# Reordering TensorE and ScalarE up to the first attention scores in a deformable-attention kernel

## The chip, the cores and the metric

The kernel runs on one core of a Trainium2 chip. The metric is device time in microseconds (us), from start to end of one execution; lower is better. All data is float32. Where the text says fp32r, a matrix operand is stored in a reduced form of float32 that TensorE takes in one pass instead of two.

## The reference, cut to what matters

The input x has 4 images of 16 x 16 tokens with 128 channels. Two layers follow each other; the change touches the first one, up to its scores.

```python
x_ln = layernorm(x, ln_g, ln_b)                   # read as a [b, c, h, w] image by reshape
q = x_flat @ wq + bq
o = gelu(depthwise_conv7x7(q, stride=2) + dw_b)   # 8 x 8 per image
offsets = pointwise_conv(o)                       # 2 numbers for each of 64 positions
grid = reference_points + tanh(offsets)
interp = bilinear_sample(x, grid)                 # 64 sampled rows per image: the keys
k = v = interp @ wv + bv
qh, kh, vh = heads(q @ mq_w + mq_b), heads(k @ mk_w + mk_b), heads(v @ mv_w + mv_b)
att = softmax(qh @ kh.T) @ vh                     # 8 heads, 256 queries, 64 keys per image
z = att @ mo_w + mo_b + x
x1 = gelu(layernorm(z) @ mlp_w + mlp_b) + z
```

The second layer takes a two-dimensional Hartley transform of x1 over the image columns and channels, applies a small two-layer network per frequency with a soft threshold, transforms back, and adds x1.

## The kernel before, in words

Each engine has its own hand-written program and they meet at semaphores. A token tile is 128 tokens; there are 8 tiles, two to an image ("batch" in the code). PSUM is 8 banks of 512 float32 columns, named `ps_s` (two, scores and before that the q image), `ps_t` (two), `ps_av`, `ps_out` and `ps_mix` (two). `warm(bank, n)` issues n dummy 128 x 128 products of ones whose result nobody reads. A float32 product of up to 512 columns is two matmul records in the trace, with a weight load each; an fp32r one is one record. The helper `mm` has line 810 and `part` (a quarter of the array's columns) line 821, so most TensorE rows carry one of these two lines.

**Up to the convolution.** SyncE loads x in four DMAs (one per batch), then the late weights, the constants and x by channels. VectorE (DVE) takes the statistics of each batch, GpSimd (POOL) raises the variance to the power -1/2, and the tiles are normalised into `xn`: even tiles by DVE (`normalise`, L606), odd ones by ScalarE (ACT, L446). TensorE (PE) starts with six dummies, a column sum of wq, a broadcast of three rows (`rr`) over the partitions, and four more dummies (L830). Then it forms the q image: two groups of four tiles, each tile 32 records at L821, waiting for that tile's `xn`. The products of weights follow (`fw`, L843 to L852: query weights fused into `wqq`, key weights into `wvk`, value weights into `wvv`, the centered mlp weight), then the depthwise convolution (L857): 16 shifts by 4 phases of diagonal weights. The diagonals come from `tap_chunk`: two chunks by POOL (L362), two by DVE (L641). The convolution also waits for DVE's `qp` (L634), which is the q image with its normalisation completed.

**From the convolution to the scores.** Before, PE issues in this order: the bias product of the output projection (L877); the query product of batches 0 and 1 (`queries(0)`, from `xl`, the affine-completed tiles); two dummies; the offset products (L887), which wait for ACT's gelu `og`; `queries(1)`; a bias product (L892); one dummy; the sampling (L899), which is a product of the interpolation weights `wt` with x, over all batches, in two halves i = 0 and 1; the products of G = moT x mlp and the row beside it (L905); the key product over all batches, twice into two banks (L910); the value product V (L914); a dummy; and `scores_q(0)`. There, ACT runs gelu, two tanh (`th`, L474), three absolute values (`absd`, L479), the conversions of queries 2 and 3 (`qh`, `qhr`, L485), the copy of G (L489), the load of the Exp table, and the key bias `ksb`. DVE converts queries 0 and 1 (L662) before the grid arithmetic `dist` (L667), `hat`, `wt` (L675); then it copies the sampled keys to `it` (L683) and doubles them (L685), and spreads batch 0's keys over 8 head blocks as `kbr` (rounded) and `kbd` (L711). A later batch's `kbd` is POOL's, its `kbr` ACT's.

**The attention loop.** `scores_q(b)` is queries by keys, from which DVE takes row maxima (`row_max`, L696); `scores_k(b, a)` is the transposed product that goes to the exponential, with low-order corrections `qlo` and `klo` computed by POOL (L391) for batches 1 to 3. `turn_max` transposes the maxima, ACT copies them to `mxt`, `shift` subtracts them in the PSUM bank, and ACT's `exp(b)` makes the probabilities. `residual(b)` adds x to the projected output; it waits for `xcl`, which POOL computes from `xc` and ACT's `xch` (L553).

Of the kernel before, what the change touches and what calls it, by code (L numbers as in the profile page):

```python
# [32 lines left out]
ALU = mybir.AluOpType  # L33
# [5 lines left out]
B, H, W, C = 4, 16, 16, 128  # L39
# [129 lines left out]
def build(nc, x_tok, x_chan, early, taps, late, rows, const, pick, out):  # L169
    with ExitStack() as ctx:  # L170
# [3 lines left out]
        def sem(name):  # L174
            return ctx.enter_context(nc.semaphore(name))
# [98 lines left out]
        def vec(name):  # L274
# [30 lines left out]
        s_off, s_th, s_dist, s_abs, s_hat, s_wt = (  # L305
            sem("s_" + n) for n in ("off", "th", "dist", "abs", "hat", "wt"))
        s_itps, s_it, s_kps, s_kbd0, s_kbd, s_kbr0, s_kbr, s_vps, s_vbd = (
            sem("s_" + n) for n in ("itps", "it", "kps", "kbd0", "kbd", "kbr0", "kbr", "vps", "vbd"))
# [42 lines left out]
        def _(pool):  # L351
# [8 lines left out]

            pool.wait_ge(d_taps, 16)
            for c in range(2):  # L362
                tap_chunk(pool, c).then_inc(s_diag, 1)
# [31 lines left out]
            low(qlo[:, 0:2], qh[:, 0:2], qhr[:, 0:2], s_qlo)  # L395
            pool.wait_ge(s_qh2, 2)
            low(qlo[:, 2:4], qh[:, 2:4], qhr[:, 2:4], s_qlo)

# [13 lines left out]
            keys(3)  # L412
            keys_low(2)
            keys_low(3)

# [23 lines left out]
        def _(act):  # L439
# [12 lines left out]
            for k in range(2):  # L452
# [17 lines left out]
            act.activation(og[:], ps_t[1][:, 0:256].rearrange("c (b n) -> c b n", b=B), ACT.Gelu,  # L470
                           bias=vec("dw_b")).then_inc(s_og, 1)
            for n, k in enumerate((1, 0)):
                act.wait_ge(s_off, n + 1)
                act.activation(th[:, k], ps_t[k][:, 0:256].rearrange("p (b n) -> p b n", b=B),  # L474
                               ACT.Tanh).then_inc(s_th, 1)
# [5 lines left out]

            act.wait_ge(s_fb, 1)
            act.wait_ge(s_qhps, 2)
            for dst in (qh, qhr):
                act.activation(dst[:, 2:4], ps_out[:].rearrange("p (b a n) -> p b a n", b=2, a=2), ACT.Identity,  # L485
                               bias=fb[:, 0:1]).then_inc(s_qh2, 1)

            act.wait_ge(s_gps, 1)
            act.copy(lw[:, LATE_N:LATE_N + P], ps_out[:, 0:P]).then_inc(s_g, 1)  # L489
            act.activation(spare[:, 1:2], spare0[:, 0:1], ACT.Exp)  # L490

            act.wait_ge(s_kps, 2)
            act.activation(ksb[:], ps_t[1][:, 0:256].rearrange("p (b n) -> p b n", b=B), ACT.Identity,  # L493
                           bias=fb[:, 1:2]).then_inc(s_ksb, 1)

            def keys(b):
# [58 lines left out]
            keys(1)  # L555
            turned_max(0)
            products()
            keys(2)
            exp(0)
            keys(3)  # L560
# [32 lines left out]
        def _(dve):  # L593
# [62 lines left out]

            dve.wait_ge(s_obps, 1)
            dve.tensor_tensor(ob[:], ps_mix[1][:, 0:1], vec("mo_b"), ALU.add).then_inc(s_ob, 1)

            dve.wait_ge(s_qhps, 1)  # L660
            for dst in (qh, qhr):
                dve.tensor_scalar(dst[:, 0:2], ps_av[:].rearrange("p (b a n) -> p b a n", b=2, a=2), fb[:, 0:1], None,  # L662
                                  ALU.add).then_inc(s_qh, 1)

# [11 lines left out]
            dve.wait_ge(s_fb3ps, 1)  # L676
            dve.tensor_tensor(fb[:, 3:4], ps_mix[1][:, 0:1], vec("b2n"), ALU.add).then_inc(s_fb3, 1)
            dve.wait_ge(s_fb3, 1)
            dve.tensor_scalar(lim[:, 0:1], fb[:, 3:4], -1.0, -SPARSITY, ALU.mult, ALU.add).then_inc(s_lim, 1)
            dve.tensor_scalar(lim[:, 1:2], fb[:, 3:4], -1.0, SPARSITY, ALU.mult, ALU.add).then_inc(s_lim, 1)  # L680

            dve.wait_ge(s_itps, 1)
            dve.tensor_copy(it[:, :, 0, :], ps_mix[0][:, 0:256].rearrange("p (b n) -> p b n", b=B)).then_inc(s_it, 1)  # L683
            dve.wait_ge(s_it, 1)
            dve.tensor_copy(it[:, :, 1, :], it[:, :, 0, :]).then_inc(s_it, 1)  # L685

            dve.wait_ge(s_gps, 1)
            dve.wait_ge(s_g, 1)
            dve.tensor_tensor(mlp_row[:], ps_out[:, P:2 * P], rb[:, 2, :], ALU.add).then_inc(s_rows, 1)

# [78 lines left out]
            def finish(g, par):  # L769
# [3 lines left out]
                                  x1[:, t, :], ALU.add).then_inc(s_fin[par], 1)  # L773

            dve.wait_ge(s_lim, 2)
            dve.wait_ge(s_rows, 1)
# [31 lines left out]
        def _(pe):  # L808
# [20 lines left out]
            mm(ps_t[1][:, 0:3 * C], ones[0:1, :], rr[:]).then_inc(s_rbps, 1)  # L829
            warm(ps_out, 4)  # L830
            for g in range(2):
                for i in range(4):
                    pe.wait_ge((s_xn, s_xn1)[i % 2], 2 * g + i // 2 + 1)
                    for j in range(PH):
                        n = P * j + CG * i
                        for k in range(PH):
                            q = slice(CG * k, CG * k + CG)
                            last = part(ps_s[g][q, n:n + CG], k, xn[:, 4 * g + i, CG * j:CG * j + CG], wq[:, q],
                                        start=(i == 0 and j == 0))
                last.then_inc(s_qps, 1)  # L840
# [25 lines left out]

            pe.wait_ge(s_fw, 1)
            def queries(g):
                pe.wait_ge((s_xl, s_xl2)[g], 1)
                for i in range(4):  # L870
                    o = (ps_av, ps_out)[g][:, 256 * (i // 2):256 * (i // 2) + 256]
                    last = mm(o.rearrange("p (a m) -> p a m", a=2)[:, :, 64 * (i % 2):64 * (i % 2) + 64], wqq,
                              xl[:, 4 * g + i, :].rearrange("p (h a w) -> p a h w", a=2, w=8), start=(i == 0))
                last.then_inc(s_qhps, 1)

            pe.wait_ge(s_fb, 1)
            mm(ps_mix[1][:, 0:1], late_ap("mo"), fb[:, 2:3]).then_inc(s_obps, 1)  # L877
            queries(0)
            warm(ps_s[0], 2)

            pe.wait_ge(s_pwb, 2)
            pe.wait_ge(s_qbias, PH)
            pe.wait_ge(s_og, 1)
            for k in (1, 0):
                if k == 0:
                    pe.wait_ge(s_iw, 2)
                mm(ps_t[k][:, 0:256], pwb[:, k, :], og[:].rearrange("c b n -> c (b n)")).then_inc(s_off, 1)  # L887
            queries(1)

            pe.wait_ge(s_ob, 1)  # L890
            pe.wait_ge(s_m1, 1)
            mm(ps_mix[1][:, 0:1], m1[:], vec("b2k")).then_inc(s_fb3ps, 1)  # L892
# [11 lines left out]
            pe.wait_ge(s_qh2, 2)  # L904
            mm(ps_out[:, 0:P], late_ap("moT"), wmlp)  # L905
            mm(ps_out[:, P:2 * P], vec("ln_b").broadcast_to([C, P]), late_ap("mlp"), start=False).then_inc(s_gps, 1)
# [4 lines left out]
            pe.wait_ge(s_it, 2)  # L911
            pe.wait_ge(s_fb3, 1)
            for b in range(B):
                last = mm(ps_mix[1][:, P * b:P * b + P], it[:, b].rearrange("c i n -> c (i n)"), wvv,  # L914
                          start=(b == 0))
            last.then_inc(s_vps, 1)
            warm(ps_s[0], 1)

            def scores_q(b):
                pe.wait_ge(*((s_kbr, b) if b else (s_kbr0, 1)))  # L920
                if b == 2:
                    pe.wait_ge(s_qh2, 2)
# [67 lines left out]
            def residual(b):  # L990
                pe.wait_ge(s_xcl, b // 2 + 1)
                if b == 0:
                    pe.wait_ge(s_g, 1)
                    pe.wait_ge(s_rows, 1)
# [69 lines left out]

            scores_q(0)
            scores_k(0, 0)
            products()
# [101 lines left out]
```

## Time and profile before

| | before |
|---|---|
| median of 3 runs | 71.33 us (71.04 to 75.62) |
| profiled execution | 71.04 us, span 69.2 us |
| granted TensorE clock over the span, as the profile gives it | 1.0 |
| PE busy | 61.8 us (89%) |
| PE weight loads busy | 50.7 us (73%) |
| DVE busy | 45.5 us (66%) |
| ACT busy | 31.8 us (46%) |
| POOL busy | 30.6 us (44%) |

The span runs from the first to the last instruction; all starts in the rows are microseconds from its beginning. Busy time is no measure of what an engine limits: PE's matmuls are pipelined and their ends modelled, and the early and late dummies count as busy too. The chain of waits follows the work that ended last back from the end, at each step to what released it; "issue" in it is time in which an engine waited for nothing that the profile shows.

### The profile page before, as it was taken

Reading aid. Unit: us, or ns where it says so; the run is one execution under the profiler, and the core shown is the slowest. Engines: PE = TensorE matmul, PEld = TensorE weight load, DVE = VectorE, ACT = ScalarE, POOL = GpSimd, SP = SyncE. Lnnn points to the kernel's source line nnn. Section 1 sums busy time; section 2 is a strip of 40 time slices with the busy share of each in tenths; the row PEclk is TensorE's granted clock in tenths of the full one; section 3 lists DMA queues with packets and bytes.
Section 4 is the critical chain, followed back from the end, with each engine's and each line's share of the span. In section 5 each row is a group of like instructions: output and inputs, shape, how many; then the busy total and the mean of one; then the engine's idle time right before and its main releaser. Section 6 shows DMA issues by size and latency. Waiting matters only on the chain.

```text
span 69.2 us, 1904 instructions
## 1 busy us (share of the span) xinstructions
PE 61.8 (89%) x782; PEld 50.7 (73%) x782; DVE 45.5 (66%) x128; ACT 31.8 (46%) x73; POOL 30.6 (44%) x39
## 2 busy tenths in 40 slices
PE   4999992999999599999799999999999949999940
PEld 4947882977889488996585959857686748999810
DVE  0098992899009868760762978839899890995640
ACT  0732771120024947439626580209841879734400
POOL 2034799999100059599998094030744300000000
PEclk9999999999999999999999999999999999999999
DMA  0779950000000000000000000000000000000054
GB/s 0 222 202 362 407 204 0 9 0 14 0 0 0 0 9 0 0 0 0 0 0 0 0 9 0 0 0 5 0 0 0 0 0 9 0 0 0 0 159 144
DMA packets 2411, 3.04 MB, mean 44 GB/s; under 512 B 346, under 2 KB 2011, under 8 KB 2403
## 3 DMA queue, kind: packets, MB, share of 16 engines
q1 hardware_dynamic: 2112, 2.78, 11.5%
q10 hardware_dynamic: 290, 0.14, 0.9%
q8 instruction: 6, 0.10, 0.5%
q14 instruction: 3, 0.02, 0.1%
HBM read 2.40 MB, written 0.52 MB: 42 GB/s over the span
## 4 chain that ended last, share of the span: by engine, by line
PE 76%; DVE 12%; issue 4%; POOL 1%; ACT 1%; POOLq 1%; DVEq 0%
PE bank L810 53%; PE bank L821 13%; PE bank L985 6%; DVE rs L704 3%; PE bank L899 2%; DVE mx L696 2%; PE bank L960 2%; ACT absd L479 1%; DVE qh L662 1%; POOLq L170 1%; POOL rstd L430 1%; DVE qhr L662 1%; DVE u L743 1%; DVE wt L675 1%; DVE at L706 1%
## 5 line engine op out<-in xcount | busy, mean ns | idle before, releaser
L704 DVE RECIPROCAL rs<-bank 128x256 f32<-128x256 f32 x4 | 7.0, 1758 | 3.3 <-PE bank L985 3.2
L696 DVE TENSOR_REDUCE mx<-bank 128x8 f32<-128x512 f32 x8 | 5.1, 684 | 3.7 <-PE bank L810 3.7
L810 PE MATMUL bank<-ones 128*128 128x128 f32 x28 | 6.5, 394 | 1.0 <-POOL ones L352 1.0
L810 PEld LDWEIGHTS bank<-ones 128*128 128x128 f32 x28 | 5.5, 289 | 2.1 <-issue 1.1
L505 ACT ACTIVATE pt<-bank 128x512 f32<-128x512 f32 x8 | 4.3, 595 | 3.2 <-PE bank L810 3.2
L391 POOL TENSOR_TENSOR qlo<-qh,qhr 128x512 fp32r<-128x512 f32 x2 | 2.6, 1316 | 7.3 <-DVE wt L675 7.3
L821 PE MATMUL bank<-qp,diag 128*32 128x196 f32 (+5 forms) x128 | 5.5, 330 | 0.0
L358 POOL TENSOR_TENSOR rstd<-vareps,mhalf 128x2 f32<-128x2 f32 x4 | 2.8, 691 | 5.0 <-DVE vareps L603 4.9
L821 PEld LDWEIGHTS bank<-qp,diag 128*32 128x32 f32 x128 | 4.1, 110 | 1.2
L430 POOL TENSOR_TENSOR rstd<-vareps,mhalf 128x2 f32<-128x2 f32 x4 | 2.8, 698 | 4.6 <-DVE vareps L738 4.6
L821 PE MATMUL bank<-ew,xn 128*32 128x32 f32 x256 | 3.3, 221 | 1.4 <-issue 1.4
L821 PEld LDWEIGHTS bank<-ew,xn 128*32 128x32 f32 x256 | 3.1, 134 | 1.7 <-issue 1.7
L598 DVE BATCH_NORM_STATS2 stats<-xt 128x6 f32<-128x128 f32 x8 | 1.9, 283 | 3.6 <-DMA xt<-in_x_tok 3.5
L810 PE MATMUL bank<-lw,at 128*128 128x256 f32 x16 | 4.2, 385 | 0.0
L529 ACT CAST mxt<-bank 8x256 fp32r<-8x256 f32 x4 | 1.4, 362 | 6.0 <-PE bank L960 6.0
L391 POOL TENSOR_TENSOR klo<-kbd,kbr 128x512 fp32r<-128x512 f32 x3 | 3.8, 1281 | 0.0
L810 PE MATMUL bank<-qhr,kbr 128*128 128x256 f32 x12 | 3.6, 319 | 0.0
L400 POOL TENSOR_TENSOR kbd<-ksb,cs 128x512 f32<-128x512 f32 x3 | 3.1, 1046 | 1.0 <-ACT ksb L493 1.0
L391 POOL TENSOR_TENSOR xcl<-xc,xch 128x512 fp32r<-128x512 f32 x2 | 2.5, 1272 | 2.1 <-ACT xch L553 2.1
L448 ACT ACTIVATE xn<-xt,nmr,rstd 128x128 f32<-128x128 f32 x4 | 2.0, 494 | 3.1 <-DVE nmr L610 3.1
L810 PE MATMUL bank<-cs,x 128*128 128x132 f32 (+1 forms) x16 | 2.4, 290 | 1.0 <-DVE x L750 0.9
L634 DVE SCALAR_TENSOR_TENSOR qp<-bank,ew,qbias 128x128 f32<-128x128 f32 x8 | 2.2, 344 | 1.5 <-PE bank L821 1.5
(150 smaller groups left out, 167.0 us busy)
## 6 DMA issues: line engine op xcount, KB each, us to landing
cs<-in_const SPq DMA_DIRECT2D x1, 604.5 KB, 6.3
lw<-in_late SPq DMA_DIRECT2D x1, 560.0 KB, 5.3
xt<-in_x_tok SPq DMA_DIRECT2D x4, 128.0 KB, 3.4
xc<-in_x_chan SPq DMA_DIRECT2D x1, 512.0 KB, 6.7
out_tiles<-fin SPq DMA_DIRECT2D x4, 128.0 KB, 1.8
ew<-in_early ACTq DMA_DIRECT2D x1, 91.5 KB, 2.9
tw<-in_taps ACTq DMA_DIRECT2D x1, 48.0 KB, 4.3
rr<-in_rows ACTq DMA_DIRECT2D x1, 1.5 KB
```

The costliest lines, as they stand in the source:

```text
L358: pool.tensor_tensor(rstd[:, 2 * b:2 * b + 2], vareps[:, 2 * b:2 * b + 2], mhalf[:, 0:2], ALU.pow).then_inc(s_rstd, 1)
L391: pool.tensor_tensor(dst, whole, high.bitcast(F32), ALU.subtract).then_inc(done, 1)
L400: pool.tensor_tensor(kbd[:, b], ksb[:, b:b + 1, :].broadcast_to([C, HEADS, KEYS]), block8.unsqueeze(2).broadcast_to([C, HEADS, KEYS]), ALU ...
L430: pool.tensor_tensor(rstd2[:, 2 * b:2 * b + 2], vareps2[:, 2 * b:2 * b + 2], mhalf[:, 0:2], ALU.pow).then_inc(s_rstd2, 1)
L448: act.activation(xn[:, 2 * b + 1, :], xt[:, 2 * b + 1, :], ACT.Identity, bias=nmr[:, b:b + 1], scale=rstd[:, 2 * b + 1:2 * b + 2]).then_in ...
L505: act.activation(pt[:, b % 2, 2 * a:2 * a + 2, :], ps_t[a][:].rearrange("p (i n) -> p i n", i=2), ACT.Exp).then_inc(s_exp, 1)
L634: dve.scalar_tensor_tensor(out=qp[:, j, 2 * g:2 * g + 2].rearrange("p b h w -> p (b h w)").rearrange("p (t n) -> p t n", n=CG), in0=ps_s[g ...
L696: dve.tensor_reduce(mx[:, b % 2, q], ps_s[q][:].rearrange("p (i n) -> p i n", n=KEYS), AX_X, ALU.max).then_inc(s_mx, 1)
L704: dve.reciprocal(rs[:, b % 2], av_bank[b % 2][:, 256:512]).then_inc(s_rs, 1)
L810: return pe.matmul(o, lhsT, rhs, start=start, stop=stop, skip_group_check=True)
L821: return pe.matmul(o, lhsT, rhs, start=start, stop=True, skip_group_check=True, tile_position=(0, CG * k))
L985: last = pe.matmul(av_bank[b % 2][32 * i:32 * i + 32, o:o + 256], lhsT, pt[:, b % 2, i, :], start=(o == 0), stop=True, skip_group_check=Tr ...
```

## The change

- PE: the four dummies ahead of the q image are gone; one dummy stands ahead of tiles 2, 4 and 6 instead. The three later dummies are gone as well.
- POOL: the first two tap chunks wait until DVE has normalised its last tile.
- PE behind the convolution: G and its row first (into a scores bank), then the offsets, then both query products, then the two bias products together.
- Queries 0 and 1 are converted by ACT behind `absd` instead of by DVE; queries 2 and 3 by ACT between the steps of the attention loop. POOL's low part of queries 2 and 3 moves behind two of its key corrections.
- Sampling writes batch 0 to a bank of its own. DVE copies and doubles that batch in one operation, ACT the other three. The key product of batch 0 alone (64 columns) goes first, the one over all batches second. The load of the Exp table moves behind `ksb`.
- The value product V moves behind `scores_q(0)`. The limits of the soft threshold and the `mlp_row` move within DVE's queue.

```diff
...
             pool.wait_ge(d_taps, 16)
+            pool.wait_ge(s_xn, 4)
             for c in range(2):
                 tap_chunk(pool, c).then_inc(s_diag, 1)
...
             low(qlo[:, 0:2], qh[:, 0:2], qhr[:, 0:2], s_qlo)
-            pool.wait_ge(s_qh2, 2)
-            low(qlo[:, 2:4], qh[:, 2:4], qhr[:, 2:4], s_qlo)
...
             keys_low(2)
+            pool.wait_ge(s_qh2, 2)
+            low(qlo[:, 2:4], qh[:, 2:4], qhr[:, 2:4], s_qlo)
             keys_low(3)
...
                            bias=vec("dw_b")).then_inc(s_og, 1)
+            act.wait_ge(s_gps, 1)
+            act.copy(lw[:, LATE_N:LATE_N + P], ps_s[1][:, 0:P]).then_inc(s_g, 1)
...
-            act.wait_ge(s_fb, 1)
-            act.wait_ge(s_qhps, 2)
-            for dst in (qh, qhr):
-                act.activation(dst[:, 2:4], ps_out[:].rearrange("p (b a n) -> p b a n", b=2, a=2), ACT.Identity,
-                               bias=fb[:, 0:1]).then_inc(s_qh2, 1)
-
-            act.wait_ge(s_gps, 1)
-            act.copy(lw[:, LATE_N:LATE_N + P], ps_out[:, 0:P]).then_inc(s_g, 1)
-            act.activation(spare[:, 1:2], spare0[:, 0:1], ACT.Exp)
+            def queries(dst, g, done):
+                act.wait_ge(s_fb, 1)
+                act.wait_ge(s_qhps, g + 1)
+                act.activation(dst[:, 2 * g:2 * g + 2], (ps_av, ps_out)[g][:].rearrange("p (b a n) -> p b a n", b=2, a=2),
+                               ACT.Identity, bias=fb[:, 0:1]).then_inc(done, 1)
+
+            queries(qhr, 0, s_qh)
+            queries(qh, 0, s_qh)
+            act.wait_ge(s_itps, 1)
+            act.copy(it[:, 1:B], ps_mix[0][:, KEYS:B * KEYS].rearrange("p (b n) -> p b n", b=B - 1)
+                     .unsqueeze(2).broadcast_to([C, B - 1, 2, KEYS])).then_inc(s_it, 1)
...
                            bias=fb[:, 1:2]).then_inc(s_ksb, 1)
+            act.activation(spare[:, 1:2], spare0[:, 0:1], ACT.Exp)
...
             turned_max(0)
+            queries(qhr, 1, s_qh2)
             products()
+            exp(0)
             keys(2)
-            exp(0)
+            queries(qh, 1, s_qh2)
             keys(3)
             turned_max(1)
...
-            dve.wait_ge(s_obps, 1)
-            dve.tensor_tensor(ob[:], ps_mix[1][:, 0:1], vec("mo_b"), ALU.add).then_inc(s_ob, 1)
-
-            dve.wait_ge(s_qhps, 1)
-            for dst in (qh, qhr):
-                dve.tensor_scalar(dst[:, 0:2], ps_av[:].rearrange("p (b a n) -> p b a n", b=2, a=2), fb[:, 0:1], None,
-                                  ALU.add).then_inc(s_qh, 1)
+            dve.wait_ge(s_gps, 1)
+            dve.wait_ge(s_g, 1)
+            dve.tensor_tensor(mlp_row[:], ps_s[1][:, P:2 * P], rb[:, 2, :], ALU.add).then_inc(s_rows, 1)
...
-            dve.wait_ge(s_itps, 1)
-            dve.tensor_copy(it[:, :, 0, :], ps_mix[0][:, 0:256].rearrange("p (b n) -> p b n", b=B)).then_inc(s_it, 1)
-            dve.wait_ge(s_it, 1)
-            dve.tensor_copy(it[:, :, 1, :], it[:, :, 0, :]).then_inc(s_it, 1)
...
+            dve.tensor_tensor(ob[:], ps_mix[1][:, 0:1], vec("mo_b"), ALU.add).then_inc(s_ob, 1)
+            dve.tensor_tensor(fb[:, 3:4], ps_mix[1][:, 1:2], vec("b2n"), ALU.add).then_inc(s_fb3, 1)
+
+            dve.wait_ge(s_it0ps, 1)
+            dve.tensor_copy(it[:, 0], ps_s[0][:, 0:KEYS].unsqueeze(1).broadcast_to([C, 2, KEYS])).then_inc(s_it0, 1)
...
-            warm(ps_out, 4)
             for g in range(2):
                 for i in range(4):
+                    if i % 2 == 0 and g + i:
+                        warm(ps_out, 1)
                     pe.wait_ge((s_xn, s_xn1)[i % 2], 2 * g + i // 2 + 1)
...
             pe.wait_ge(s_fw, 1)
+            mm(ps_s[1][:, 0:P], late_ap("moT"), wmlp)
+            mm(ps_s[1][:, P:2 * P], vec("ln_b").broadcast_to([C, P]), late_ap("mlp"), start=False).then_inc(s_gps, 1)
+
...
-            pe.wait_ge(s_fb, 1)
-            mm(ps_mix[1][:, 0:1], late_ap("mo"), fb[:, 2:3]).then_inc(s_obps, 1)
-            queries(0)
-            warm(ps_s[0], 2)
-
             pe.wait_ge(s_pwb, 2)
             pe.wait_ge(s_qbias, PH)
             pe.wait_ge(s_og, 1)
             for k in (1, 0):
-                if k == 0:
-                    pe.wait_ge(s_iw, 2)
                 mm(ps_t[k][:, 0:256], pwb[:, k, :], og[:].rearrange("c b n -> c (b n)")).then_inc(s_off, 1)
+            queries(0)
             queries(1)
...
-            warm(ps_s[0], 1)
...
-                        last = pe.matmul(ps_mix[0][KEYS * c:KEYS * c + KEYS, KEYS * b:KEYS * b + KEYS],
-                                         wt[:, i, b, :], xt[:, 2 * b + i, c:C:2], start=(b == 0 and i == 0),
+                        last = pe.matmul((ps_mix[0] if b else ps_s[0])[KEYS * c:KEYS * c + KEYS, KEYS * b:KEYS * b + KEYS],
+                                         wt[:, i, b, :], xt[:, 2 * b + i, c:C:2], start=(b < 2 and i == 0),
                                          stop=(i == 1), skip_group_check=True, tile_position=(0, KEYS * c))
+                    if i == 1 and b == 0:
+                        last.then_inc(s_it0ps, 1)
             last.then_inc(s_itps, 1)
...
+            pe.wait_ge(s_it0, 1)
+            pe.wait_ge(s_qh, 2)
+            mm(ps_av[:, 0:KEYS], wvk, it[:, 0, 0, :]).then_inc(s_kps, 1)
             pe.wait_ge(s_it, 1)
-            pe.wait_ge(s_qh, 2)
-            for bank_ in (ps_av, ps_t[1]):
-                mm(bank_[:, 0:256], wvk, it[:, :, 0, :]).then_inc(s_kps, 1)
...
+            mm(ps_t[1][:, 0:256], wvk, it[:, :, 0, :]).then_inc(s_kps, 1)
...
             scores_q(0)
+            values_in()
             scores_k(0, 0)
```

## Rows read from the trace of the kernel before

**Rows 1.** Chain of waits in order of time: start us, us, what.

```profile
7.76 2.45 PE bank L821 x175
10.22 1.42 issue
11.64 0.75 PE bank L821 x50
12.39 1.65 PE bank L810 x14
14.04 5.44 PE bank L821 x128
19.48 1.33 PE bank L810 x10
...
20.83 0.75 DVE qh L662
...
24.27 1.35 PE bank L899 x32
```

**Rows 2.** Timeline of PE: start us, us, engine, line, operation, tiles, count.

```profile
5.69 2.08 PE L810 MATMUL bank<-ones 128*128 128x128 f32 x8
7.70 2.52 PE L821 MATMUL bank<-ew,xn 128*32 128x32 f32 x193
...
20.63 0.61 PE L810 MATMUL bank<-ones 128*128 128x128 f32 x4
```

**Rows 3.** DMA queues from 7 to 9.1 us: packets, MB, share of 16 engines.

```profile
q1 hardware_dynamic: 221, 0.83, 97.6%
```

**Rows 4.** DMA queues from 9.1 to 10.2 us.

```profile
q1 hardware_dynamic: 53, 0.17, 37.7%
q8 instruction: 1, 0.02, 5.3%
```

**Rows 5.** Timelines of DVE, ACT and POOL up to the convolution.

```profile
5.39 0.34 DVE L612 TENSOR_SCALAR xn<-xt,mv,rstd 128x128 f32<-128x128 f32 x1
...
6.82 0.34 DVE L612 TENSOR_SCALAR xn<-xt,mv,rstd 128x128 f32<-128x128 f32 x1
...
8.70 2.05 POOL L322 TENSOR_TENSOR diag<-tw 128x512 f32<-128x512 f32 x2
...
9.01 0.82 DVE L612 TENSOR_SCALAR xn<-xt,mv,rstd 128x128 f32<-128x128 f32 x1
9.13 0.49 ACT L448 ACTIVATE xn<-xt,nmr,rstd 128x128 f32<-128x128 f32 x1 [0.52 <-DVE nmr L610]
```

**Rows 6.** Timeline of PE from the offsets to the first scores.

```profile
21.08 1.03 PE L810 MATMUL bank<-og,pwb 128*128 128x256 f32 x4
...
27.12 1.05 PE L810 MATMUL bank<-fw,it 128*128 128x128 f32 x8
...
28.15 0.71 PE L810 MATMUL bank<-kbr,qhr 128*128 128x512 f32 x2
28.70 1.02 PE L810 MATMUL bank<-qh,kbd 128*128 128x256 f32 x4
```

**Rows 7.** Timelines of ACT and DVE in the same stretch.

```profile
19.55 0.47 ACT L470 ACTIVATE og<-bank,ew 128x256 f32<-128x256 f32 x1 [5.29 <-PE bank L821]
21.71 0.81 ACT L474 ACTIVATE th<-bank 128x256 f32<-128x256 f32 x2 [1.69 <-PE bank L810]
...
23.74 0.67 ACT L485 ACTIVATE qh<-bank,fb 128x512 f32<-128x512 f32 x1
...
25.67 0.42 DVE L683 COPY it<-bank 128x256 f32<-128x256 f32 x1 [0.47 <-PE bank L899]
...
26.89 0.75 DVE L711 SCALAR_TENSOR_TENSOR kbr<-bank,fb,cs 128x512 fp32r<-128x512 f32 x1
```

**Rows 8.** Timelines of POOL and PE at the first residual.

```profile
39.88 2.51 POOL L391 TENSOR_TENSOR xcl<-xc,xch 128x512 fp32r<-128x512 f32 x2 [2.14 <-ACT xch L553]
...
41.62 0.45 PE L810 MATMUL bank<-iw,xch 128*128 128x256 f32 x2
```

More of the change, by code:

```diff
@@ L306, in build @@
             sem("s_" + n) for n in ("off", "th", "dist", "abs", "hat", "wt"))
+        s_it0ps, s_it0 = sem("s_it0ps"), sem("s_it0")
         s_itps, s_it, s_kps, s_kbd0, s_kbd, s_kbr0, s_kbr, s_vps, s_vbd = (
@@ L676, in _ @@
             dve.wait_ge(s_fb3ps, 1)
[L677 to L680, printed above, removed]
-            dve.wait_ge(s_itps, 1)
-            dve.tensor_copy(it[:, :, 0, :], ps_mix[0][:, 0:256].rearrange("p (b n) -> p b n", b=B)).then_inc(s_it, 1)
-            dve.wait_ge(s_it, 1)
-            dve.tensor_copy(it[:, :, 1, :], it[:, :, 0, :]).then_inc(s_it, 1)
-            dve.wait_ge(s_gps, 1)
-            dve.wait_ge(s_g, 1)
-            dve.tensor_tensor(mlp_row[:], ps_out[:, P:2 * P], rb[:, 2, :], ALU.add).then_inc(s_rows, 1)
+            dve.tensor_tensor(ob[:], ps_mix[1][:, 0:1], vec("mo_b"), ALU.add).then_inc(s_ob, 1)
+            dve.tensor_tensor(fb[:, 3:4], ps_mix[1][:, 1:2], vec("b2n"), ALU.add).then_inc(s_fb3, 1)
+            dve.wait_ge(s_it0ps, 1)
+            dve.tensor_copy(it[:, 0], ps_s[0][:, 0:KEYS].unsqueeze(1).broadcast_to([C, 2, KEYS])).then_inc(s_it0, 1)
             def row_max(b):
@@ L773, in finish @@
                                   x1[:, t, :], ALU.add).then_inc(s_fin[par], 1)
+            dve.wait_ge(s_fb3, 1)
+            dve.tensor_scalar(lim[:, 0:1], fb[:, 3:4], -1.0, -SPARSITY, ALU.mult, ALU.add).then_inc(s_lim, 1)
+            dve.tensor_scalar(lim[:, 1:2], fb[:, 3:4], -1.0, SPARSITY, ALU.mult, ALU.add).then_inc(s_lim, 1)
             dve.wait_ge(s_lim, 2)
@@ L884, in _ @@
             for k in (1, 0):
-                if k == 0:
-                    pe.wait_ge(s_iw, 2)
                 mm(ps_t[k][:, 0:256], pwb[:, k, :], og[:].rearrange("c b n -> c (b n)")).then_inc(s_off, 1)
+            queries(0)
             queries(1)
-            pe.wait_ge(s_ob, 1)
+            pe.wait_ge(s_fb, 1)
             pe.wait_ge(s_m1, 1)
-            mm(ps_mix[1][:, 0:1], m1[:], vec("b2k")).then_inc(s_fb3ps, 1)
-            warm(ps_s[0], 1)
+            mm(ps_mix[1][:, 0:1], late_ap("mo"), fb[:, 2:3])
+            mm(ps_mix[1][:, 1:2], m1[:], vec("b2k"), start=False).then_inc(s_fb3ps, 1)
             for i in range(2):
@@ L898, in _, with values_in @@
                     for c in range(2):
-                        last = pe.matmul(ps_mix[0][KEYS * c:KEYS * c + KEYS, KEYS * b:KEYS * b + KEYS],
-                                         wt[:, i, b, :], xt[:, 2 * b + i, c:C:2], start=(b == 0 and i == 0),
+                        last = pe.matmul((ps_mix[0] if b else ps_s[0])[KEYS * c:KEYS * c + KEYS, KEYS * b:KEYS * b + KEYS],
+                                         wt[:, i, b, :], xt[:, 2 * b + i, c:C:2], start=(b < 2 and i == 0),
                                          stop=(i == 1), skip_group_check=True, tile_position=(0, KEYS * c))
+                    if i == 1 and b == 0:
+                        last.then_inc(s_it0ps, 1)
             last.then_inc(s_itps, 1)
-            pe.wait_ge(s_qh2, 2)
-            mm(ps_out[:, 0:P], late_ap("moT"), wmlp)
-            mm(ps_out[:, P:2 * P], vec("ln_b").broadcast_to([C, P]), late_ap("mlp"), start=False).then_inc(s_gps, 1)
+            pe.wait_ge(s_it0, 1)
+            pe.wait_ge(s_qh, 2)
+            mm(ps_av[:, 0:KEYS], wvk, it[:, 0, 0, :]).then_inc(s_kps, 1)
             pe.wait_ge(s_it, 1)
-            pe.wait_ge(s_qh, 2)
-            for bank_ in (ps_av, ps_t[1]):
-                mm(bank_[:, 0:256], wvk, it[:, :, 0, :]).then_inc(s_kps, 1)
[L911 to L917, printed above, removed]
+            mm(ps_t[1][:, 0:256], wvk, it[:, :, 0, :]).then_inc(s_kps, 1)
+            def values_in():
+                pe.wait_ge(s_ob, 1)
+                pe.wait_ge(s_fb3, 1)
+                for b in range(B):
+                    last = mm(ps_mix[1][:, P * b:P * b + P], it[:, b].rearrange("c i n -> c (i n)"), wvv,
+                              start=(b == 0))
+                last.then_inc(s_vps, 1)
             def scores_q(b):
                 pe.wait_ge(*((s_kbr, b) if b else (s_kbr0, 1)))
+                if b == 0:
+                    pe.wait_ge(s_g, 1)
+                    pe.wait_ge(s_rows, 1)
                 if b == 2:
-                    pe.wait_ge(s_qh2, 2)
+                    pe.wait_ge(s_qh2, 1)
                 if b >= 1:
@@ L992, in residual @@
                 if b == 0:
-                    pe.wait_ge(s_g, 1)
-                    pe.wait_ge(s_rows, 1)
+                    pe.wait_ge(s_qh2, 2)
                     pe.wait_ge(s_iwl, 1)
```

## The prediction, made before any run of the change

> **What bounds the kernel now.** I read the chain of waits in order of time first: TensorE (PE) holds the thread nearly everywhere up to the first scores, so what matters there is when PE may start its next job and what stands ahead of it in its queue. Three places on this stretch of the chain are not useful PE work [rows 1]. From 10.22 to 11.64 us PE stands still for 1.42 us and the cause given is only "issue". At 19.48 there are ten matmul records, 1.33 us, between the end of the convolution and VectorE's (DVE's) query conversions, and these (qh at 20.83, then qhr) come ahead of the grid arithmetic. At 24.27 the sampling starts, 1.35 us, and batch 0 has to wait for all four batches. The timeline of PE then shows the dummies that fill the early time [rows 2], the DMA queues what was on the way during the stall [rows 3, 4], the timeline of the other engines when normalised tiles are there [rows 5], and the timelines from 19 to 30 us the order of PE, ScalarE (ACT) and DVE that the change rewrites [rows 6, 7]. Last I looked for a place behind the scores where an earlier start could be given back: the first residual [rows 8].
>
> The profiled execution took 71.04 us (span 69.2 us, 1.84 us around it); the median of the three runs is 71.33. The sum is made against 71.04. From no change a measurement here tells about 2%, that is 1.4 us.
>
> **Part 1, up to the convolution.** *Dummies.* Four of them (eight records) run from 5.69 for 2.08 us, 0.52 us each; three single ones come back, ahead of tiles 2, 4 and 6. Tile 0 is normalised at 5.39 + 0.34 = 5.73 [rows 5], so PE can start tiles at about 5.75 instead of 7.70 [rows 2]. It doesn't keep these 1.95 us, since it then waits for data: tile 2 is ready at 6.82 + 0.34 = 7.16 [rows 5]. Before, PE came to tile 2 at 7.70 plus two tiles of about 0.41 us (193 records, 32 to a tile, in 2.52 us), 8.5. So in the middle of this stretch PE is 1.3 us earlier; its end is bound by tile 7 at 9.13 + 0.49 = 9.62 [rows 5]. The three new dummies lie where PE would wait for tiles, and cost at most 0.5 us, if the last one is still running when tile 6 is there.
>
> *The stall.* At 10.22 PE had tile 6 (9.01 + 0.82 = 9.83) and tile 7 (9.62) [rows 5], and stood still inside tile 6, after one of its records. It lacked no data. In the 1.1 us before, exactly one packet of the queue named "instruction" was moved [rows 4]; from 10.2 on the DMA engines had nothing left to do. I read the stall as PE having run out of instructions: the next block was moved in that window and was usable at 11.64. Such a block must have been asked for when PE reached a certain point of its program, some way before the packet. If PE reaches that point earlier, so does the block. From below, the block isn't earlier at all (0); from above, it is earlier by the whole 1.95 us of the start. I take 1.3, the lead at tile 2: the packet moved after 9.1, the request came somewhat before that, and at 8.5 PE was at tile 2. PE then resumes at about 10.3 and needs the 0.75 us of the last two tiles [rows 1]: their end moves from 12.39 to about 11.1. The weight products (1.65) and the convolution (5.44) follow [rows 1]. Their other inputs hold: DVE's four qp operations lie beside the products as they did before.
>
> The Trainium skill (Runtime: NRT & Kernel Launch, Instruction fetch mechanics) says that instructions stream in through a DMA queue in 16 KiB blocks of 256, and that crossing a block costs little, "mostly hidden". The trace has the block (0.02 MB) but not the hiding, if my reading of the 1.42 us is right. By the page's rule the stall has another cause and stays: that is the first rival.
>
> *POOL's wait.* GpSimd (POOL) now waits for tile 6 before its tap products (8.70, 2.05 us for two). In their shadow DVE's tile 6 took 0.82 us, against 0.34 for the same operation at 6.82 [rows 5]. So tile 6 comes at 9.35, and the taps end at about 11.45 instead of 10.75. The convolution starts at 12.7 at the earliest, so they are hidden by 1.2 us; behind them POOL has xg, xl, and the m1 chain, 0.7 us later, with m1 still wanted only after 20. If this cover were gone it would cost the 0.7. Value 0.
>
> **Part 2, from the end of the convolution to the first scores** (in the old time scale, convolution ending at 19.48). *Offsets first.* The gelu ends at 19.55 + 0.47 = 20.02 [rows 7]. Meanwhile PE does the two products for G and its row, four records of the shape of the late dummies at 20.63, 0.61 us [rows 2]; ACT's copy of G, 128 elements a row against the 256 of a tanh of 0.4, fits before the tanh. The offsets start at 20.05 instead of 21.08: 1.03 gained. DVE no longer has qh and qhr (0.75 + 0.66) ahead of dist. The tanh moves from 21.71 to 20.68 and with it the whole ACT and DVE ping-pong up to wt. PE has 0.9 of offsets (1.03 with the tail of the last record [rows 6]), twice 0.9 of queries (eight records each, as V, which with a dummy takes from 27.12 to 28.15 [rows 6]) and, as an allowance, 0.3 of one-column products: free at 23.1, and the first wt is there at 23.2, so the sampling starts at 23.24 instead of 24.27 [rows 1]. The cover of the queries is thus tight: 0.1 us.
>
> *Batch 0 on its own.* Sampling ends at 24.59, but batch 0 after a quarter of its second half, 24.1. DVE has ob and fb3 before, one column each, and then copies 128 elements in one operation: between half and all of the 0.42 that 256 elements took at 25.67 [rows 7]; I take 0.25, and 24.45 as its end. Query conversions go to ACT behind absd, two of 0.67 as at 23.74 [rows 7], done at 24.1. The key product of 64 columns takes about 0.25 (a quarter of the columns of the 1.03 for two 256-column ones at 21.08 [rows 6], halved), plus a wait's passing, and kbr 0.75 as at 26.89 [rows 7]: ready at 25.5 instead of 27.6. But PE has the other key product in between, which waits for ACT's copy of three batches (24.65 to 25.15) and takes 0.5: the first scores start at 25.7 instead of 28.15 [rows 6]: the 0.5 is half of the two at 21.08, and ACT's copy, 384 elements, is put at 0.5 by its conversions of 512 in 0.67. Gain there 2.45.
>
> *V behind the scores.* The eight V records (1.05, at 27.12 [rows 6]) now stand between the scores and the first transposed product, which starts after 25.7 + 0.5 + 0.9 = 27.1 instead of 28.70 [rows 6]. kbd is ready at 26.2 and row_max ends at 27.6, so PE stays the bound. The gain that goes on is 28.70 - 27.1 = 1.6, the 2.45 less the V products.
>
> *What it gives back.* ACT gets the batch 2 and 3 queries (0.67 each) between turned_max(0) and exp(0), and between keys(2) and keys(3). That makes exp(0) about 0.1 late and turned_max(1) come just in time. POOL gets qlo of batches 2 and 3 between klo(2) and klo(3), about 1.3 us, and its kbr inputs come later: xc and xcl keep little of the 1.6. POOL had 2.14 us of idle time ahead of xcl at 39.88, waiting for ACT [rows 8]; that is used up, and xcl(0) ends at about 40.2 where PE, at 41.62 before and 40.0 after, asks for it [rows 8]. I take 0.3 lost here; bounds 0 and 0.7 (POOL later by 0.5 more). The limits (one column) and mlp_row (128, against 0.42 for 256 [rows 7]) move to places where DVE waits for the tanh or for scores: 0, and at most 0.4 if it didn't wait there.
>
> **Sum.** 1.3 + 1.6 - 0.3 = 2.6; 71.04 - 2.6 = 68.4 us. With bounds of 0 to 1.95 on part 1 and 0.9 to 1.6 on part 2, the forecast itself holds from 67.4 to 69.5.
>
> **Rivals.** (1) *The stall stays where it is.* DMA engines are full of loads until 9.1 (97.6% [rows 3]) and the block is moved only when these thin out. For: its packet falls just into the window with 37.7% load [rows 4]. Against: instructions have their own queue, and 9.2 is also what PE's position would give. Part 1 is 0, and the time 71.04 - 1.3 = 69.7. (2) *ACT and POOL take the place of PE.* If the conversions on ACT (four of 0.67) push turned_max(1) and xcl behind PE by another microsecond, part 2 is worth 0.3 at the scores' end: 71.04 - 1.3 - 0.3 = 69.4; with little of part 1 as well, 70.5. For: both margins are under 0.3 us. Against: ACT is busy only 46% of the span, and POOL 44%. (3) *Slower: the clock.* A dummy takes 0.52 us at 5.69, and two take 0.45 from 20.63 to 21.08 [rows 2], so PE works at its lower level (1.2 GHz) early and at 2.4 later; the profile gives a granted clock of 1.0 for the whole span, so only durations show it. If taking dummies out kept the lower level until the convolution is over, products and convolution (1.65 + 5.44) would take twice as long: 68.4 + 7.1 = 75.5. It decides from 5.2 us spent on such work at the lower level on, half of which equals the 2.6 gained: with the products starting at 11.1, a rise later than about 16 us. For: it is early PE work that is taken out. Against: tiles take its place from 5.75 on, with three dummies in their gaps, so PE stands idle for no more than 0.5 us up to 9.9.
>
> The Trainium skill (TensorE: Matmul & The Clock Gate, Part 1) says that the throttled clock is the default and that activity releases it, which speaks against removing dummies. By this rule alone rival 3 would be likelier; the nearly unbroken tile work is why it gets little.
>
> **How the numbers follow.** Forecast 60%; stall stays 15%; ACT and POOL 16%; clock 6%; 3% for something unseen that makes it slower. The range of 8 in 10 takes in the first three but for the ends: 67.2 to 70.4. Faster by over 2% (under about 69.8): nearly all of the forecast (0.57), two thirds of rivals 1 and a third of 2 (0.15): 0.72. Within 2%: 0.20. Slower: the clock and most of the unseen, 0.08.
>
> **What would show it.** Right: first tile records at about 5.8, the issue gap much shorter and its end near 10.3, the convolution starting near 12.7, tanh 1.03 closer to the convolution's end, the scores 6.2 us after it instead of 8.7, and PE asking for xcl(0) about when it is there. Wrong: the gap ends again at 11.6; the weight products taking twice their 1.65 us; PE idle before shift(1) on ACT's turned_max; the first residual later than the chain ahead of it.

## The result, and the profile after

The ratio of the changed kernel's time to that of the kernel before is 0.985 (95% interval 0.978 to 0.991): a gain of 1.5%, about 1.1 us of 71.04, where 3.7% had been forecast. The medians of all runs, 71.01 us (69.72 to 75.33, 12 runs) against 74.17 (71.04 to 76.55, 12 runs), lie further apart, since both kernels have executions in which TensorE's clock rises late (in the first profile of the changed kernel, 75.33 us, the convolution takes 7.96 us instead of 5.51), and the ratio leaves those out. The lines here are from a second profile of the same kernel (`after_again` below: 69.76 us, span 68.0).

The chain of waits of the changed kernel in order of time, start, duration, what:

```profile
9.09 1.01 PE bank L821 x64
10.10 0.72 PE bank L810 x2
10.82 0.18 PE bank L821 x3
11.00 0.51 issue
11.51 0.73 PE bank L821 x49
12.24 1.65 PE bank L810 x14
13.90 5.44 PE bank L821 x128
19.34 0.64 PE bank L810 x4
...
20.03 0.68 PE bank L810 x2
...
20.73 0.39 ACT th L478
...
23.30 1.35 PE bank L897 x32
...
24.70 0.45 PE bank L810 x2
...
25.17 0.76 DVE kbr L708
...
25.98 3.60 PE bank L810 x24
```

Against [rows 1]: the stall inside tile 6 is still there. The chain calls 0.51 us of it "issue", but it ends at 11.51, where it ended at 11.64 before; PE only came to it later. The convolution ends at 19.34 instead of 19.48: 0.14 us for the whole of part 1. From there to the end of the span it is 68.0 - 19.34 = 48.7 us, against 69.2 - 19.48 = 49.7: 1.0 to 1.1 us for part 2. DVE's query conversions are gone from the chain; kbr of batch 0 stands in it now, and PE waits for it. The transposed product, which the forecast follows to the end, starts 8.09 us after the convolution instead of 9.22 [rows 6]:

```profile
27.43 1.03 PE L810 MATMUL bank<-qh,kbd 128*128 128x256 f32 x4
```

The timeline of PE in the same stretch shows how the early part went:

```profile
5.65 0.76 PE L821 MATMUL bank<-ew,xn 128*32 128x32 f32 x64 [0.69 <-DVE xn L621]
6.34 0.49 PE L810 MATMUL bank<-ones 128*128 128x128 f32 x2
7.28 1.08 PE L821 MATMUL bank<-ew,xn 128*32 128x32 f32 x64 [0.45 <-DVE xn L621]
8.29 0.80 PE L810 MATMUL bank<-ones 128*128 128x128 f32 x2
9.02 1.08 PE L821 MATMUL bank<-ew,xn 128*32 128x32 f32 x64
10.03 0.79 PE L810 MATMUL bank<-ones 128*128 128x128 f32 x2
10.75 0.25 PE L821 MATMUL bank<-ew,xn 128*32 128x32 f32 x3
```

The first tile starts at 5.65, 2.05 us earlier than in [rows 2], as forecast. But the lead melts: from 7.28 on a pair of tiles and its dummy take 1.74 us, and at tile 6 (10.75) PE is 0.5 us behind the old kernel's 10.2. The DMA queues from 7 to 9.1 and from 9.1 to 10.2 us, as [rows 3] and [rows 4]:

```profile
q1 hardware_dynamic: 223, 0.80, 94.2%
...
q1 hardware_dynamic: 32, 0.10, 23.1%
q8 instruction: 1, 0.02, 6.0%
```

The one packet of instructions is again moved only in the second window, when the loads thin out, though PE had been at tile 2 since 7.28.

### The profile page after: what moved, and what is told of

The parts are those of the page before. It is cut to its first block, busy times and chain, and to the rows that moved or that the text cites. A ratio compares the mean times of both kernels' runs of the same rounds, so it can differ in the third digit from the quotient of the medians.

```text
span 73.5 us, 1887 instructions
## 1 busy us (share of the span) xinstructions
PE 66.5 (90%) x772; PEld 52.4 (71%) x772; DVE 43.3 (59%) x125; ACT 33.4 (45%) x76; POOL 29.5 (40%) x39
## 4 chain that ended last, share of the span: by engine, by line
PE 77%; DVE 10%; issue 4%; ACT 2%; POOL 1%; POOLq 1%; DVEq 0%
PE bank L810 51%; PE bank L821 17%; PE bank L987 6%; DVE rs L701 2%; PE bank L897 2%; DVE mx L693 2%; PE bank L962 1%; ACT absd L483 1%; POOLq L170 1%; POOL rstd L432 1%; DVE u L740 1%; ACT it L495 1%; DVE dist L672 1%; DVE wt L680 1%; DVE fin L769 1%
## 5 line engine op out<-in xcount | busy, mean ns | idle before, releaser
L821 PE MATMUL bank<-qp,diag 128*32 128x196 f32 (+5 forms) x128 | 8.0, 424 | 0.0
L821 PEld LDWEIGHTS bank<-qp,diag 128*32 128x32 f32 x128 | 4.8, 138 | 2.9 <-issue 1.5
L821 PEld LDWEIGHTS bank<-ew,xn 128*32 128x32 f32 x256 | 4.0, 155 | 3.5 <-issue 2.1
L810 PE MATMUL bank<-ones 128*128 128x128 f32 x18 | 5.3, 457 | 1.0 <-POOL ones L353 1.0
L821 PE MATMUL bank<-ew,xn 128*32 128x32 f32 x256 | 4.6, 242 | 1.6 <-issue 1.5
L810 PEld LDWEIGHTS bank<-ones 128*128 128x128 f32 x18 | 4.1, 324 | 1.2 <-POOL ones L353 1.0
L472 ACT ACTIVATE og<-bank,ew 128x256 f32<-128x256 f32 x1 | 0.5, 473 | 8.2 <-PE bank L821 8.2
L810 PE MATMUL bank<-lw,at 128*128 128x256 f32 x16 | 4.2, 385 | 0.0
L810 PE MATMUL bank<-qhr,kbr 128*128 128x256 f32 x12 | 3.5, 318 | 0.0
```

The lines of the kernel that those rows point to most:

```text
L810: return pe.matmul(o, lhsT, rhs, start=start, stop=stop, skip_group_check=True)
L821: return pe.matmul(o, lhsT, rhs, start=start, stop=True, skip_group_check=True, tile_position=(0, CG * k))
```

## The experiments

**The loads out of the way, in both kernels.** x by channels is 512 KB and is first read at 35.3 us in the kernel before. (A line that an edit adds moves the lines behind it: L811 and L822 below, or L823 where two lines were added, are the L810 and L821 of the kernels without it.)

```diff
+            sp.wait_ge(s_convps, 1)
             sp.dma_start(xc[:], x_chan).then_inc(d_xc, 16)
```

In the changed kernel:

> The changed kernel, with the load of x by channels (512 KB, wanted only at the residual) issued when the convolution is done instead of with the first loads. Theory L: PE's next block of instructions is moved only when the early loads thin out, whatever PE has reached by then (its packet started at 9.19 us before and at 10.31 after, each time just as the loads ended). Then the loads end about 1.3 us earlier (512 KB of some 2.3 MB in 8.3 us is 1.8, less what the other queues leave unused), the block's packet starts near 9.0, and the stall of PE shrinks from 1.54 us to under 0.5: about 1.0 to 1.3 us faster than the changed kernel, ratio to before near 0.97. Theory P: the block comes a fixed time after PE reaches a point of its program. Then the stall stays at about 1.5 us and the time at that of the changed kernel, ratio 0.985.

In the kernel before:

> The kernel before, with that load issued behind the convolution. Theory L: the stall of 1.42 us shrinks here too, by what the loads end earlier, to about 0.3 us; 1.0 us faster than before, ratio 0.985. Theory P: the stall stays, ratio 1.00.

**Each part alone.** The changed kernel with the old early part:

```diff
             pool.wait_ge(d_taps, 16)
-            pool.wait_ge(s_xn, 4)
...
+            warm(ps_out, 4)
             for g in range(2):
                 for i in range(4):
-                    if i % 2 == 0 and g + i:
-                        warm(ps_out, 1)
```

> The changed kernel with part 1 undone: four dummies ahead of the tiles as before, none between them, and no wait of POOL for the last tile; part 2 alone. If part 1 was worth nothing at the higher clock (theory L), the ratio is that of the change, 0.985, from part 2 alone (1.1 us measured from the convolution's end to the end). If part 1 did gain what was forecast, this is 1.3 us slower than the change, ratio 1.00. If the old dummies make the clock rise earlier, the executions of this kernel spread less upward than those of the change.

The kernel before with the new early part (the same lines the other way):

> The kernel before with part 1 alone: no four dummies, one ahead of tiles 2, 4 and 6, and POOL's wait. Theory L: the stall ends with the loads, so the ratio is 1.00 (0.99 to 1.01). Theory P and the forecast: 1.3 us faster, ratio 0.982. If the dummies between the tiles hurt at the lower clock (0.73 us each against 0.52 in a row), it is above 1.00.

And this one with the late load too:

> The kernel before with part 1 and with the load of x by channels issued behind the convolution: the fourth corner of a square (neither 1.000; late load alone 0.997; part 1 alone 0.995). Theory M (the block is moved at the later of two points: when PE has come near it, and when the loads thin out): each edit alone removes the limit that isn't the later one, both together remove the stall. Then no issue gap before tile 6's end, the convolution starts near 13.1 instead of 13.97, and the ratio is 0.983 to 0.988. Rival: the two small effects add, 0.991 or more, and the gain seen in the changed kernel with the late load comes from part 2.

| ratio to before (95% interval) | loads as they were | late load |
|---|---|---|
| before | 1 | 0.997 (0.993 to 1.001) |
| before with the new early part | 0.995 (0.989 to 1.000) | 0.979 (0.972 to 0.986) |
| changed, with the old early part | 0.982 (0.975 to 0.989) | not run |
| changed | 0.985 (0.978 to 0.991) | 0.965 (0.958 to 0.971) |

The changed kernel with the late load fell where theory L put it. Alone, the late load gave nothing in the kernel before, which theory L had not allowed for. Theory M, formed from that, expected 0.983 to 0.988 for both edits together; 0.979 came out, lower, with 0.983 inside the interval, and far from the 0.991 of two effects that add. Part 2 alone has the whole ratio of the change. That the old dummies make the clock rise earlier is not shown: two of the six runs with them took 73.9 and 74.4 us.

The traces show why. DMA queues from 8 to 9 and 9 to 10 us of the kernel before with the late load:

```profile
q1 hardware_dynamic: 40, 0.11, 26.6%
...
q8 instruction: 1, 0.02, 7.2%
q1 hardware_dynamic: 5, 0.02, 5.8%
```

The engines were on average three quarters free from 8 to 9, and still the packet came after 9: PE reached tile 2 only at 8.5. Its chain:

```profile
10.30 1.62 issue
11.92 0.75 PE bank L822 x50
```

The kernel before with the new early part and the old loads, from 8 to 9 and from 9 to 10:

```profile
q1 hardware_dynamic: 111, 0.39, 96.3%
...
q1 hardware_dynamic: 49, 0.15, 36.6%
q8 instruction: 1, 0.02, 5.5%
```

Here PE was at tile 2 at 7.6, the engines were full up to 9, and the packet again came after 9. Only with both, in the changed kernel with the late load, is it moved between 8 and 9:

```profile
q1 hardware_dynamic: 27, 0.06, 15.6%
q8 instruction: 1, 0.02, 6.3%
```

and the chain has no stall; a dummy runs straight into the last two tiles:

```profile
9.24 1.01 PE bank L822 x64
10.25 0.51 PE bank L811 x2
10.76 0.69 PE bank L822 x50
11.45 1.65 PE bank L811 x14
13.11 5.44 PE bank L822 x128
```

In the kernel before with both edits the packet also moves between 8 and 9, but in the last part of it (after 8.6), and a short stall is left, where theory M had expected none:

```profile
10.54 0.25 PE bank L823 x3
10.78 0.17 issue
```

Its convolution starts at 13.3 instead of 14.0.

So the block comes at the later of two points: somewhat after PE nears it, and when the loads leave room. In the kernel before both lay near 9.2 us, and the change moved one. Which instruction of PE asks for the block no row shows; where the loads had thinned out in time, the packet came 0.3 to 0.9 us after the start of tile 2.

**Part 2, edit by edit**, on the changed kernel with the late load (0.965), whose times scatter least. V ahead of the scores again:

```diff
-            scores_q(0)
             values_in()
+            scores_q(0)
             scores_k(0, 0)
```

> The changed kernel with the late load (ratio 0.965), but V ahead of the first scores again. Theory of the forecast: V behind the scores is what lets the scores start early; with V ahead the scores come 0.6 to 0.9 us later and that goes on to the end: ratio near 0.975. Rival: what goes on to the end is PE's own queue (V, transposed product, products, turned maxima), which holds the same work in either order, and row_max has 1.6 us of slack before turn_max: ratio 0.965 within 0.003, or a little lower since V fills the 0.4 us in which PE waits for kbr.

Measured 0.965 (0.959 to 0.972): the rival, that PE's own queue is what goes on to the end. (The prediction's sum has it so as well: it takes V's time off the 2.45 us again.) Moving V, one of the edits of the change, is thus worth nothing. The span behind the convolution was even 0.3 us shorter (table below). Timeline of PE:

```profile
24.92 1.05 PE L811 MATMUL bank<-fw,it 128*128 128x128 f32 x8
25.73 0.70 PE L811 MATMUL bank<-kbr,qhr 128*128 128x512 f32 x2
26.27 1.03 PE L811 MATMUL bank<-qh,kbd 128*128 128x256 f32 x4
```

V (24.92) fills the time in which PE would wait for kbr, and the transposed product starts 7.8 us after the convolution (26.27 - 18.49) instead of 8.1.

Queries ahead of the offsets again:

```diff
+            queries(0)
             pe.wait_ge(s_pwb, 2)
...
-            queries(0)
             queries(1)
```

> The changed kernel with the late load, but the query product of batches 0 and 1 ahead of the offsets again (0.95 us of PE). If the offsets' chain through tanh and wt sets the sampling, as forecast, everything behind moves by 0.85 to 0.95 us: ratio 0.977 to 0.979. If PE's queue set it, nothing changes, since PE's work up to the sampling is the same: 0.965.

Measured 0.978 (0.969 to 0.987), as the forecast had it, though its interval still overlaps a little with that of 0.965 (0.958 to 0.971). By the trace the sampling starts 0.6 us later after the convolution, less than the 0.85 to 0.95 expected, in part since PE had been waiting some 0.2 us for the gelu. With the queries gone from the place where they filled this time, PE waits 0.94 us for wt (0.83 in the kernel before):

```profile
23.00 1.35 PE L898 MATMUL bank<-xt,wt 128*64 128x64 f32 x32 [0.94 <-DVE wt L681]
```

All keys together:

```diff
             pe.wait_ge(s_it0, 1)
+            pe.wait_ge(s_it, 1)
             pe.wait_ge(s_qh, 2)
             mm(ps_av[:, 0:KEYS], wvk, it[:, 0, 0, :]).then_inc(s_kps, 1)
-            pe.wait_ge(s_it, 1)
```

> The changed kernel with the late load, but batch 0's key product waits for ACT's copy of the other batches too, so batch 0 has no path of its own from there. The copy ends 0.54 us after batch 0's, so kbr and the first scores come 0.5 us later. If the kbr of batch 0 sets when PE goes on (PE waits 0.44 us for it), 0.5 us slower: 0.971 to 0.973. If PE's queue hides it, 0.965 to 0.967.

The ratio, 0.966 (0.956 to 0.975), is too wide to tell the two apart. The one trace speaks for the first: PE waits twice, for the copies and for kbr, and the span behind the convolution is 0.5 us longer. (The first row names DVE's copy, but that ended at 25.74; ACT's, which the edit makes PE wait for, ended at 26.28. This execution's early part ran long, which the last column of the table leaves out.)

```profile
26.38 0.89 PE L811 MATMUL bank<-it,fw 128*128 128x64 f32 x4 [0.62 <-DVE it L687]
27.63 0.73 PE L811 MATMUL bank<-kbr,qhr 128*128 128x512 f32 x2 [0.36 <-DVE kbr L709]
```

| profiled execution | span | convolution's end | from there to the end |
|---|---|---|---|
| before | 69.2 | 19.48 | 49.7 |
| changed | 68.0 | 19.34 | 48.7 |
| changed, late load | 67.2 | 18.55 | 48.6 |
| + V first | 66.8 | 18.49 | 48.3 |
| + queries first | 67.7 | 18.42 | 49.3 |
| + keys together | 69.6 | 20.44 | 49.2 |

(Compared is the last column, which leaves the early part out.)

**The rest of the early part**, on the kernel with the late load and V first. The changed kernel as it is, for reference:

> The changed kernel once more, unaltered, for a profile in which TensorE's clock rises early, beside the others of this call. Ratio 0.985. If the stall is set by the loads, its end lies 2.3 to 2.6 us after the start of the one instruction packet between 8.5 and 10.5 us, and the packet starts when the loads thin out, whatever tile PE is at.

Measured 0.981 (0.967 to 0.996); the packet started inside 9.1 to 10.2, and the stall ended at 11.51, as shown above. Without the three single dummies:

```diff
-                    if i % 2 == 0 and g + i:
-                        warm(ps_out, 1)
```

> The changed kernel with the late load and V ahead of the scores (0.965), without the three single dummies. In the trace each takes 0.73 us at the lower clock and pushes the tiles behind their data: tile 6 starts at 10.4 to 10.7 where its data is there at 9.35. If they are pure loss, the tiles end about 0.8 us earlier: ratio 0.954. If they carry the clock (without them PE has gaps of 0.5 us between the tiles, and the clock rises later than the 9.5 to 10.4 us seen with them), products and convolution start at the lower level: 0.965 to 1.00, with a wide spread of the single times.

All six runs, 70.06 to 73.72 us (median 72.43), are longer than any of the kernel that it was taken from (68.61 to 69.45). Timeline of PE:

```profile
7.23 2.56 PE L822 MATMUL bank<-ew,xn 128*32 128x32 f32 x137 [0.46 <-DVE xn L622]
10.89 0.97 PE L822 MATMUL bank<-ew,xn 128*32 128x32 f32 x55 [1.10 <-issue]
...
14.87 7.43 PE L822 MATMUL bank<-qp,diag 128*32 128x256 f32 x128
```

The tiles do reach the end of the block sooner (9.8), but the block isn't there and the stall is back: its packet moved after 8.2, as it does with the dummies, and PE went on at 10.89. The weight products behind it take 3.08 us instead of 1.65 and the convolution 7.43 instead of 5.51, so part of this ran at the lower level of 1.2 GHz. "Pure loss" falls. How much each of the two costs stays open, and so does what kept the clock low: the first profile of the changed kernel has the dummies and a stall of 1.54 us, and its products and convolution ran low too (3.08 and 7.96 us). Without POOL's wait:

```diff
-            pool.wait_ge(s_xn, 4)
```

> The changed kernel with the late load and V ahead of the scores (0.965), without POOL's wait for the last normalised tile. By the forecast the wait is worth nothing where PE comes to tile 6 late anyway: 0.965 within 0.003, with DVE's last tile at 0.8 us instead of 0.34. If tile 6 is what PE waits for, up to 0.4 us slower: 0.970.

Measured 0.966 (0.959 to 0.974), six runs from 68.60 to 69.18: the wait is worth nothing, as forecast, though without it DVE's last tile took 0.82 us.

The best versions are the changed kernel with the late load, with either order of V and with or without POOL's wait: 0.965 to 0.966, better than both kernels.

## Why the prediction was wrong

**Part 1, the stall: the step that failed.** "I take 1.3, the lead at tile 2" held PE's position for the only limit and gave the loads 15% as a rival. The runs give 0.14 us by the trace, and a ratio for the new early part alone that can't be told from 1. The reading of the stall itself holds up: PE runs out of instructions. It stops after the same number of matmul records behind the broadcast of `rr`, 201, whatever they are: 8 of dummies and 193 of tiles before, 6 and 195 in the changed kernel, 201 of tiles without the single dummies. What was missing is that the lower bound (the loads) and the estimate (the position) were two conditions that must both be met. With the loads moved, a gain of the forecast size is there: 0.965 against 68.4 / 71.04 = 0.963. That the two agree so closely is partly luck: by the profiles the convolution ends 0.93 us earlier, not 1.3, and 1.1 us come behind it, 2.0 in all instead of 2.6. Rival 1's 69.7 us is near what was measured for the change (0.985 of 71.04 is 70.0), but it is half of the truth: where only the loads were moved, the stall stayed.

The range written beside the sum, 67.4 to 69.5, doesn't follow from its bounds: 1.95 + 1.6 and 0 + 0.9 off 71.04 give 67.5 to 70.1.

The Trainium skill (Runtime: NRT & Kernel Launch, Instruction fetch mechanics) says that crossing a block is mostly hidden. In the kernel before it cost 1.42 us; it was hidden in the changed kernel with the late load, where the packet moved soon after 8 us and PE, with its dummies, came to the end of its block after 10 (not at 9.8, as without them). The measurement decides: in this stretch of short matmuls it isn't hidden unless the packet is early enough, and full DMA engines are not the only reason for a late one (1.62 us of stall in the kernel before with the late load).

**Part 1, the dummies: mis-sized.** "At most 0.5 us" for all three: each takes 0.73 us where the clock is low (8.29 to 9.02), against 0.52 in a row of four [rows 2], and PE then reaches tile 6 at 10.75 although its data is there at 9.4. That this cost nothing here is due to the stall behind it. Yet without them, in the kernel with the late load, things are worse, so they aren't mere filling.

**Part 1, POOL's wait: right.** Tile 6 took 0.34 us again, and the one kernel in which the wait was taken out alone lost nothing (0.966 against 0.965).

**Part 2: right in mechanism, 1.1 us instead of 1.3.** From the convolution's end, measured against forecast: offsets at 0.69 us (0.57), sampling 3.96 (3.76), first scores 6.64 (6.2), transposed product 8.09 (7.6). The 0.45 us at the scores build up on the way: counted from the convolution's end, the offsets were 0.1 late, the sampling 0.2, the end of batch 0's copy 0.3 and the end of kbr, behind a key product of 0.45 us where 0.25 was put, 0.55. That used up the 0.2 that kbr was to have in hand, so it was kbr that PE waited for, not the other key product. (By the rows both end at 25.93, but their ends are modelled; with V put between, in the kernel with the late load, V starts 24.92 - 24.39 = 0.53 us after the start of that product, and the scores, without V between, 25.18 - 24.43 = 0.75 us after it.) So the transposed product gained 9.22 - 8.09 = 1.13 instead of 1.6. That the queries' place sets the sampling, and that PE's queue and not the scores' start goes on to the end, the runs confirmed, the first by a ratio and a trace, the second by the equal ratios of the two orders of V.

**What it gives back: nothing, instead of 0.3.** POOL and PE at the first residual of the changed kernel, timelines:

```profile
38.93 2.51 POOL L393 TENSOR_TENSOR xcl<-xc,xch 128x512 fp32r<-128x512 f32 x2
...
40.35 0.45 PE L810 MATMUL bank<-iw,xch 128*128 128x256 f32 x2
```

POOL's idle time ahead of xcl is used up, as forecast for [rows 8], but the first xcl ends at 40.20 and PE asks at 40.35: 21.0 us after the convolution instead of 22.1. Rival 2 didn't come.

**Rival 3, the clock,** didn't reverse the comparison. It isn't idle either: without the single dummies the convolution ran partly at the lower level. That agrees with the Trainium skill (TensorE: Matmul & The Clock Gate, Part 1), by which activity releases the throttle, but no run here shows whether the dummies or the stall decided it.

## What to carry to other kernels

When a stall has two possible releasers that lie close together, removing one shows nothing, and neither does removing the other; test both at once before giving a mechanism up, and price an edit by the later of the two. A load that nobody needs for 30 us is not free: it can hold up the instructions of an engine that touches none of its data. And work that is moved to the back of an in-order queue gains only what the queue was waiting for, so look at the sum of the queue, not at the start of its most urgent item.

## What the hardware showed that was not expected

The DMA engines' data holds up instructions: in the kernels with all early loads the block's packet was moved only when the loads' share had fallen from over 90% to under 40%, and with 512 KB of them moved away it came about 1 us earlier in the changed kernel. In the changed kernel TensorE went on at most 2.4 us after it (packet after 9.1, next instruction at 11.51).

The granted-clock column can't be trusted in the first 20 us of the span. (The clock is given as a share of 2.4 GHz, so 0.50 is the lower level.) Busy time by stretch in the changed kernel (start and end, length, busy time of the five engines, granted clock, DMA share, GB/s):

```profile
6.00:7.00 1.00, 0.83 (x48) 0.59 (x34) 0.96 (x7) 0.00 (x0) 0.07 (x1) 1.00 1.03 410
7.00:8.00 1.00, 0.72 (x53) 0.72 (x57) 0.96 (x7) 0.86 (x2) 0.62 (x1) 0.64 1.01 408
8.00:9.00 1.00, 1.00 (x30) 0.73 (x21) 1.00 (x8) 0.49 (x1) 0.69 (x1) 0.50 0.91 370
```

Here it falls to 0.50 where PE had stood idle for 0.69 and 0.45 us between tiles, and a pair of tiles goes from 0.76 to 1.08 us. In the kernel with the late load the pair at 9.24 takes the same 1.01 us as the one at 9.09 here, under a column that reads 1.00:

```profile
9.00:10.00 1.00, 1.00 (x64) 0.83 (x64) 1.00 (x5) 1.00 (x4) 0.64 (x1) 1.00 0.00 0
```

In the kernel without the single dummies it reads 1.00 as well, while the convolution goes through 16 records in one stretch and 32 in a later one:

```profile
16.00:17.00 1.00, 1.00 (x16) 0.55 (x12) 0.97 (x2) 0.00 (x0) 1.00 (x2) 1.00 0.00 0
...
19.00:20.00 1.00, 1.00 (x32) 0.72 (x24) 0.00 (x0) 0.00 (x0) 0.00 (x0) 1.00 0.00 0
```

Durations of equal matmuls are the better clock.
